# Graph kernel, node stage: sources made by full-precision matmuls on 64 partitions each, and VectorE's products in 20 instructions per tile

## Chip, cores and metric

One core of one Trainium2 chip runs the whole program. The metric is device time in microseconds (us), the median of several executions. Engines are named as in the profile: PE is TensorE, DVE is VectorE, ACT is ScalarE, POOL is GpSimd, SP is the queue that issues most of the transfers.

## The reference

50,000 nodes with 160 features each (64 scalars, and 32 vectors of 3 components), and 50,000 edges. Everything is float32.

```
h   = max(layernorm(x), 0)
# edge stage: a message for every edge, summed over the edges of a node
m0  = s @ Wm_ss * dist + (v . r) @ Wm_vv ...        # s, v: h of the edge's other node
m1  = (s @ Wm_sv) * r + (v @ Wm_vs) * dist ...
agg = segment_sum(concat(m0, m1), row)              # a0: 64 scalars, a1: 32 vectors
# node stage: bilinear in the node's own h (xs, xv) and its sums (a0, a1)
u0 = einsum('nu,nv,uvw->nw',  xs, a0, Wu_ss) + einsum('nui,nvi,uvw->nw',  xv, a1, Wu_vv)
u1 = einsum('nu,nvi,uvw->nwi', xs, a1, Wu_sv) + einsum('nui,nv,uvw->nwi', xv, a0, Wu_vs)
u0 += xs @ Lu_s;  u1 += xv @ Lu_v
out = x + h + concat(u0, u1)
```

(Constant factors are left out.)

## The kernel before

**Two stages.** `edges` runs 100 rounds of 500 edges (and 500 nodes' layernorm), `nodes` runs 100 tiles of T = 500 nodes. All five engines run their own instruction streams and meet at semaphores. Features lie on the partitions, nodes along the free dimension. The edge stage's rounds end in indirect transfers by POOL (L376 gathers, L391 adds the sums to the table `agg`); it also writes h, turned, to DRAM (`hs`, `hv`), and a float32r "high" part and the remainder, the "low" part, of its scalars to `hp` (`ht_high` by ACT L591, `ht_low` by DVE L465, two transfers L322).

**A node tile.** `chunks` is the list of 32 products that DVE makes per tile (L1116), in the order "vsqsvqsqsvssqvss": a "v" is three chunks ("vv", k, c), an "s" two chunks ("sv", k) and ("vs", k), a "q" one chunk ("ss", ...). Each chunk multiplies one PSUM bank of `ring` (500 columns, four banks in turn), broadcast over 2, 3 or 4 blocks, with as many blocks of 500 columns from `s_a`, `v_a` or `v_b`:

- "vv": 12 chunks of 1000 elements per partition into `VP`; POOL then adds their three components (L984, L987).
- "sv" and "vs": 8 + 8 chunks of 1500 elements into `P`.
- "ss": 4 chunks of 2000, 1000, 1000 and 1000 elements into `P`.

For "vv" and "ss" the bank is filled by an ACT copy (`fill`, L1051). For "sv" and "vs" it is a matmul's result (`source`, L1171): the stationary operand is a float32r weight matrix of 128 x 128 in a high and a low half, so two matmuls of 500 columns for each source, over 128 partitions that hold the high and the low part of the moving operand (`h_parts` loaded from `hp`; `parts`, made from the sums in `A` by ACT L1011, POOL L967, PE L1160 and ACT L1033). PE multiplies each P, G and VP by narrow weights (32 output columns, four groups of columns of the array) into the accumulators `U0` and `U1` (L1198, L1214, L1236). A float32 matmul of the code is two MATMUL instructions in the trace. POOL makes eleven products G of 1000 elements (L977), in two buffers.

**Order at the edge of a tile.** PE's `body` begins with the linear term `lin_s` (L1203), which overwrites `U0` and so waits until ACT has copied `U0` of the tile before (`u0_out`, L1082). That copy waits for the last products of POOL to be taken (`taken_g`, `taken_v`). Behind `lin_s` stand, in PE's queue, the sources of chunks 3 and 4, `back(t - 1)` (L1248, L1249: turns the tile before's result, which DVE adds to X in `finish`, L1130), a G product and `lin_v`:

```python
            if not is0(t):
                pe.wait_ge(u0_out, t)
            accumulate(0, u, None)
            ...
                if n + 3 < NCH and chunks[n + 3][0] == "sv":
                    source(t, u, n + 3)
                    source(t, u, n + 4)
```

Engines execute in order. `G_AFTER` and `V_AFTER` give the chunk behind which PE takes each G and VP; three of the four VP are taken in pieces (`rides`) beside the three-group matmuls of "sv" and "vs".

Of the kernel before, what the change touches and what calls it, by code (L numbers as in the profile page):

```python
# [5 lines left out]
F32 = mybir.dt.float32  # L6
# [8 lines left out]
R = 125  # L15
SUB = 4
# [24 lines left out]
HL = 2 * S  # L41


def program(nc, x, src, dst, attr, consts, weights, out):
# [10 lines left out]
    hp = nc.dram_tensor("h_high_low", [NT, 2 * S, T], F32).ap()  # L55
# [13 lines left out]
    with ExitStack() as whole:  # L69
        def keep(name, shape, dt=F32):  # L70
            return whole.enter_context(nc.sbuf_tensor(name, shape, dt))

        ident = keep("ident", [128, 128])
        ident_r = keep("ident_r", [128, 128], F32R)
        w_ss = keep("w_ss", [128, JS * KS, S])
        w_vv = keep("w_vv", [128, JV * KV, S])
        w_sv = keep("w_sv", [128, 2, KW * 128], F32R)
        w_vs = keep("w_vs", [128, 2, KW * 128], F32R)
        sum_w = keep("sum_w", [128, KW, V])
        lin_s = keep("lin_s", [128, 2, 128], F32R)  # L80
        lin_v = keep("lin_v", [128, V])
        back_s = keep("back_s", [128, S])
        back_v = keep("back_v", [128, D])
        with ExitStack() as ctx:
            edge_w = ctx.enter_context(nc.sbuf_tensor("edge_w", [128, 544], F32))
            prepared = setup(nc, ctx, agg, N, consts, weights, ident, ident_r, edge_w, w_ss, w_vv, w_sv, w_vs,
                             sum_w, lin_s, lin_v, back_s, back_v)
            edges(nc, ctx, N, ET, x, x_t, src_col, src_row, dst_col, attr_t, consts, agg, hs, hv, hp, ident,
                  edge_w, prepared)
        with ExitStack() as ctx:  # L90
            nodes(nc, ctx, NT, x_t, agg_t, out_t, hs_rows, hv_rows, hp, bs, bv, ident, ident_r, w_ss, w_vv, w_sv,
                  w_vs, sum_w, lin_s, lin_v, back_s, back_v)


def setup(nc, ctx, agg, N, consts, weights, ident, ident_r, edge_w, w_ss, w_vv, w_sv, w_vs, sum_w,
          lin_s, lin_v, back_s, back_v):

    sv_raw = ctx.enter_context(nc.sbuf_tensor("sv_raw", [128, KW * 128], F32))
    vs_raw = ctx.enter_context(nc.sbuf_tensor("vs_raw", [128, KW * 128], F32))
    lin_raw = ctx.enter_context(nc.sbuf_tensor("lin_raw", [128, 128], F32))  # L100
# [7 lines left out]
    scaled = ctx.enter_context(nc.semaphore("weights_scaled"))  # L108
    high = ctx.enter_context(nc.semaphore("weights_high"))
# [3 lines left out]
             (sv_raw[:, :], weights["w_sv"]), (vs_raw[:, :], weights["w_vs"]),  # L113
             (sum_w[:, :, :], consts["sum_w"]),
             (lin_raw[:, :], weights["lin_s"]), (lin_v[:, :], weights["lin_v"]),
             (lin_s_eye[:, :], consts["lin_s_eye"]), (lin_v_eye[:, :], consts["lin_v_eye"]),
             (back_s[:, :], consts["back_s"]), (back_v[:, :], consts["back_v"])]
    splits = ((lin_raw, lin_s), (sv_raw, w_sv), (vs_raw, w_vs))
# [29 lines left out]
    def scale_node_weights(dve):  # L148
        dve.wait_ge(loaded, 16 * len(loads))
        dve.scalar_tensor_tensor(out=lin_raw[:, :], in0=lin_raw[:, :], scalar=INV8, in1=lin_s_eye[:, :],  # L150
                                 op0=ALU.mult, op1=ALU.add).then_inc(scaled, 1)
# [4 lines left out]
        for raw in (sv_raw, vs_raw):  # L156
            dve.tensor_scalar(raw[:, :], raw[:, :], INV_SQRT2048, None, ALU.mult).then_inc(scaled, 1)

    def high_weights(act):
        act.wait_ge(loaded, 16 * len(loads))  # L160
        act.wait_ge(edge_loaded, 16 * len(edge_loads))
        act.activation(ident_r[:, :], ident[:, :], ACT.Copy)
        for n, (raw, w) in enumerate(splits):
            act.wait_ge(scaled, n + 1)
            act.activation(w[:, 0, :], raw[:, :], ACT.Copy).then_inc(high, 1)

    def low_weights(dve):
        for n, (raw, w) in enumerate(splits):
            dve.wait_ge(high, n + 1)
            dve.tensor_tensor(w[:, 1, :], raw[:, :], w[:, 0, :].bitcast(F32), ALU.subtract)  # L170
# [4 lines left out]
    def table_clear(pool):  # L175
# [3 lines left out]
            high_weights, low_weights, edge_weights_ready, table_clear)  # L179
# [10 lines left out]
def edges(nc, ctx, N, ET, x, x_t, src_col, src_row, dst_col, attr_t, consts, agg, hs, hv, hp, ident, edge_w,  # L190
          prepared):
    (load_edge_weights, load_node_weights, clear_some, pieces, scale_edge_weights, scale_node_weights,
     high_weights, low_weights, edge_weights_ready, table_clear) = prepared
# [21 lines left out]
    ht_high = [sb(f"ht_high{u}", [S, T], F32R) for u in range(2)]  # L215
    ht_low = [sb(f"ht_low{u}", [S, T], F32R) for u in range(2)]
# [36 lines left out]
    low_ready = sem("ht_low_ready")  # L253
# [49 lines left out]
    def _(sp):  # L303
# [10 lines left out]
        def store_turned(n, u):  # L314
# [5 lines left out]
            sp.wait_ge(low_ready, n + 1)  # L320
# [39 lines left out]
        for u in range(2):  # L360
            sp.wait_ge(ht_stored[u], 16 * 7 * ET // 2)
# [57 lines left out]
    def _(dve):  # L419
# [112 lines left out]
        def body(n, v):  # L532
# [23 lines left out]
    def _(act):  # L556
# [65 lines left out]
        def body(n, v):  # L622
# [15 lines left out]
            if isinstance(n, int) and n == 2:  # L638
                high_weights(act)
# [72 lines left out]
def nodes(nc, ctx, NT, x_t, agg_t, out_t, hs_rows, hv_rows, hp, bs, bv, ident, ident_r, w_ss, w_vv, w_sv,  # L712
          w_vs, sum_w, lin_s, lin_v, back_s, back_v):

# [15 lines left out]
    hl = sb("hl", [R, SUB, HL], F32R)  # L730
    st = sb("st", [128, 2, T])

    parts = [sb(f"parts{u}", [128, T], F32R) for u in range(2)]
    h_parts = [sb(f"h_parts{u}", [128, T], F32R) for u in range(2)]
    s_a = [sb(f"s_a{u}", [128, JS, T]) for u in range(2)]
    s_b = sb("s_b", [128, KS, T])
    v_a = [sb(f"v_a{u}", [128, JV, C3, T]) for u in range(2)]
    v_b = [sb(f"v_b{u}", [128, C3, T]) for u in range(2)]
    v_more = sb("v_more", [128, KV - 1, C3, T])
    NP = 3  # L740
    P = [sb(f"P{r}", [128, max(SS_SIZES), T]) for r in range(NP)]
    VP = [sb(f"VP{r}", [128, C3, JV, T]) for r in range(2)]
    G = [sb(f"G{r}", [128, JG, T]) for r in range(2)]
# [5 lines left out]
    NR = 4  # L749
    ring = [ctx.enter_context(nc.psum_tensor(f"ring{r}", [128, 512], F32)) for r in range(NR)]  # L750
# [5 lines left out]
    s_in = [sem(f"s_in{k}") for k in range(KS)]  # L756
    v_in = [sem(f"v_in{u}") for u in range(2)]
    v_more_in = sem("v_more_in")
    hi_ready = sem("hi_ready")
    hl_ready = sem("hl_ready")  # L760
    hl_turned = sem("hl_turned")
    parts_ready = sem("parts_ready")
# [18 lines left out]
    H_LOADS = 16 * (1 + 2 + 1)  # L781
# [7 lines left out]
    def vv(k):  # L789
        return [("vv", k, c) for c in range(C3)]  # L790

    def sv(k):
        return [("sv", k, 0), ("vs", k, 0)]
# [7 lines left out]
    for i, what in enumerate(ORDER):  # L801
        n = ORDER[:i].count(what)
        chunks += vv(n) if what == "v" else sv(n) if what == "s" else [ss[n]]
    NCH = len(chunks)
    assert NCH % NR == 0
# [4 lines left out]
    NCP, NSP = c_before[NCH], NCH - c_before[NCH]  # L810
    last_vv = max(n for n, ch in enumerate(chunks) if ch[0] == "vv")
    last_k0 = max(n for n, ch in enumerate(chunks) if ch[0] == "ss" and ch[1] == 0)
# [21 lines left out]
    for start, name in sorted(((V_AFTER if name[0] == "v" else G_AFTER)[int(name[1:])], name) for name in RIDERS):  # L834
        free = [n for n in range(start, NCH) if chunks[n][0] in ("sv", "vs") and n not in rides][:4]
        assert len(free) == 4
        for i, n in enumerate(free):
            rides[n] = (name[0], int(name[1:]), i)
    for what in "gv":

        done = sorted([(n, m) for n in after for w, m in after[n] if w == what]
                      + [(n - 0.5, rides[n][1]) for n in rides if rides[n][0] == what and rides[n][2] == 3])
# [25 lines left out]
    def _(sp):  # L868
        def load_sums(t):
            if not is0(t):  # L870
                sp.wait_ge(hl_ready, t)
                sp.sem_inc(passed_sp, 1)
# [509 lines left out]
```

## Time and profile before

| | |
|---|---|
| median of 3 runs | 6614.54 us (6612.32 to 6619.99) |
| the profiled execution | 6607.67 us, its span 6605.9 us |
| busy share of the span | PE 90%, DVE 89%, POOL 88%, ACT 43% |
| granted TensorE clock | 0.972 of 2.4 GHz over the span, 1.00 in the node stage |
| edge stage | about 0 to 1780 us, 100 rounds |
| node stage | about 1840 to 6600 us, 100 tiles |
| moved by DMA | 995 MB, mean 151 GB/s |

The profiled execution is one of several and lies 6.9 us below the median of the runs. Its span is the time from the first to the last instruction; 1.8 us of its own time lie around it. A busy share is an average over both stages. Durations of neighbouring instructions on DVE overlap by about 0.08 us, so the distance between two starts is what an instruction costs in a row of them. Ends of matmuls are modelled, their starts are recorded.

### The profile page before, as it was taken

The numbers are of one execution on the slowest core, as the hardware profiler recorded it, in microseconds if no ns is written. First come the engines' busy times: TensorE is split into PE (matmuls) and PEld (weight loads), VectorE is DVE, ScalarE is ACT, GpSimd is POOL, SyncE is SP. The second block draws the span as 40 slices with busy tenths as digits, with TensorE's granted clock in tenths as the row PEclk, the third lists the DMA queues.
The fourth block names the chain that finished last, engine by engine and source line by source line (L and its number), as shares of the span: only waits on it lengthen the run. The fifth ranks groups of instructions, "written<-read, shape, count | busy, mean of one in ns | idle before, by whom it ended". The sixth has DMA issues, their size and how long they took to land.

```text
span 6605.9 us, 128864 instructions
## 1 busy us (share of the span) xinstructions
PE 5968.5 (90%) x40400; PEld 3052.3 (46%) x40400; DVE 5878.4 (89%) x9732; ACT 2823.3 (43%) x5005; POOL 5792.2 (88%) x2829
## 2 busy tenths in 40 slices
PE   3888888888689999999999999999999999999998
PEld 3888888888623333333333333333333333333333
DVE  4777777777589999999999999999999999999998
ACT  3555555555333434343434343433334343434343
POOL 4777777777689999999999999999999999999998
PEclk7999999999899999999999999999999999999999
DMA  7555555555476767767676767676767777676764
GB/s 269 113 109 109 110 109 111 110 108 110 87 174 163 163 163 162 164 161 166 158 168 158 169 157 166 162 164 163 162 162 163 163 162 164 161 166 159 168 158 114
DMA packets 552090, 994.99 MB, mean 151 GB/s; under 512 B 237052, under 2 KB 426092, under 8 KB 535804
## 3 DMA queue, kind: packets, MB, share of 16 engines
q1 hardware_dynamic: 349932, 895.81, 57.5%
q0 software_dynamic: 202000, 97.69, 8.9%
q14 instruction: 135, 1.11, 0.0%
q8 instruction: 23, 0.38, 0.0%
HBM read 771.78 MB, written 220.12 MB: 150 GB/s over the span
## 4 chain that ended last, share of the span: by engine, by line
POOL 47%; issue 23%; PE 1%; POOLq 1%; DMA 0%; SPq 0%; DVE 0%; ACT 0%; ACTq 0%; DVEq 0%
POOL G L977 32%; POOL VP L984 14%; POOL hl L967 1%; POOL VP L987 1%; POOLq L976 0%; PE U L1214 0%; DMA v_more<-sum_vectors 0%; PE U L1198 0%; PE ring L1171 0%; DMA A<-agg 0%; DMA sum_vectors<-st 0%; POOLq L983 0%; POOLq L986 0%; PE prep L1248 0%; POOLq L858 0%
## 5 line engine op out<-in xcount | busy, mean ns | idle before, releaser
L977 POOL TENSOR_TENSOR G<-s_a,s_b 128x1000 f32<-128x1000 f32 x1100 | 2548.2, 2344 | 297.1 <-PE U L1214 275.4
L1198 PE MATMUL U<-P,sum_w 128*32 128x500 f32 x9600 | 1579.0, 588 | 138.7 <-DVE P L1116 138.6
L1116 DVE TENSOR_TENSOR P<-ring,v_b 128x1500 f32<-128x1500 f32 x800 | 1370.3, 1713 | 143.5 <-PE ring L1171 142.6
L1116 DVE TENSOR_TENSOR VP<-ring,v_a 128x1000 f32<-128x1000 f32 x1200 | 1362.1, 1191 | 102.0 <-ACT ring L1051 61.3
L1116 DVE TENSOR_TENSOR P<-ring,v_a 128x1500 f32<-128x1500 f32 x800 | 1368.1, 1710 | 0.0
L1214 PE MATMUL U<-G,w_ss 128*32 128x500 f32 x8800 | 1204.1, 591 | 7.4 <-POOL G L977 1.3
L1236 PE MATMUL U<-VP,w_vv 128*32 128x500 f32 x2400 | 1193.9, 590 | 0.0
L1051 ACT ACTIVATE ring<-v_more 128x500 f32<-128x500 f32 x900 | 532.7, 592 | 1502.3 <-DVE P L1116 1492.1
L391 POOL DMA_INDIRECT agg<-total,to_i x400 | 818.0, 2045 | 271.8 <-DMA agg<-total,to_i 126.6
L987 POOL TENSOR_TENSOR VP<-VP 128x1000 f32<-128x1000 f32 x400 | 935.6, 2339 | 31.4
L984 POOL TENSOR_TENSOR VP<-VP 128x1000 f32<-128x1000 f32 x400 | 938.1, 2345 | 0.0
L1198 PEld LDWEIGHTS U<-P,sum_w 128*32 128x32 f32 x9600 | 309.0, 108 | 1089.8 <-DVE P L1116 738.0
L690 PE MATMUL acc<-msg,same 125*125 125x164 f32 x3200 | 785.0, 400 | 1.1 <-ACT total L610 1.1
L690 PEld LDWEIGHTS acc<-msg,same 125*125 125x125 f32 x3200 | 753.4, 324 | 1.3 <-issue 1.3
L376 POOL DMA_INDIRECT xg<-x,dst_i x400 | 508.4, 1271 | 188.6 <-issue 124.4
L1214 PE MATMUL U<-P,w_ss 128*32 128x500 f32 x4000 | 637.6, 584 | 0.0
L1116 DVE TENSOR_TENSOR P<-ring,s_a 128x1000 f32<-128x1000 f32 (+1 forms) x400 | 580.4, 1451 | 0.0
L1171 PE MATMUL ring<-h_parts,w_sv 128*128 128x500 f32 x1600 | 566.2, 435 | 0.3 <-DVE VP L1116 0.3
L1171 PE MATMUL ring<-parts,w_vs 128*128 128x500 f32 x1600 | 515.7, 403 | 11.2 <-DVE VP L1116 11.2
L676 PE MATMUL lin<-edge_w,turned 128*125 128x256 f32 x800 | 293.5, 452 | 253.2 <-DVE msg L505 252.8
L1171 PEld LDWEIGHTS ring<-h_parts,w_sv 128*128 128x128 f32 x1600 | 246.6, 188 | 501.9 <-DVE VP L1116 246.1
L1214 PEld LDWEIGHTS U<-G,w_ss 128*32 128x32 f32 x8800 | 226.6, 108 | 511.1 <-issue 324.9
(95 smaller groups left out, 7525.1 us busy)
## 6 DMA issues: line engine op xcount, KB each, us to landing
v_more<-sum_vectors SPq DMA_DIRECT2D x400, 562.5 KB, 9.4
s_a<-h_scalars SPq DMA_DIRECT2D x100, 1000.0 KB, 10.0
s_b<-sum_scalars SPq DMA_DIRECT2D x800, 125.0 KB, 4.5
v_a<-h_vectors SPq DMA_DIRECT2D x200, 375.0 KB, 5.1
v_b<-sum_vectors SPq DMA_DIRECT2D x400, 187.5 KB, 5.3
sum_vectors<-st SPq DMA_DIRECT2D x600, 62.5 KB, 1.7
agg<-zeros POOLq DMA_DIRECT2D x25, 1262.5 KB, 40.8
xn<-x SPq DMA_DIRECT2D x100, 312.5 KB
```

What stands on the lines that cost most here:

```text
L376: pool.indirect_dma_start(xg[v][:, a, :], None, x, bass.IndirectOffsetOnAxis(ap=dst_i[v][:, a:a + 1], axis=0))\
L391: pool.indirect_dma_start(agg, bass.IndirectOffsetOnAxis(ap=to_i[u][:, a:a + 1], axis=0), total[u][:, a, 0:D], None, compute_op=ALU.add)\
L690: ins = nc.tensor.matmul(acc[0:R, a, 0:D + SUB], same[u][:, b, a:T:SUB], msg[u][:, b, :], start=(b == 0), stop=(b == SUB - 1))
L977: nc.gpsimd.tensor_tensor(G[(u * NG + g) % 2][:, :, :], s_a[u][:, j0:j0 + JG, :], s_b[:, k, :].unsqueeze(1).broadcast_to((128, JG, T)), AL ...
L984: nc.gpsimd.tensor_tensor(vp[:, 0, :, :], vp[:, 0, :, :], vp[:, 1, :, :], ALU.add)\
L987: nc.gpsimd.tensor_tensor(vp[:, 0, :, :], vp[:, 0, :, :], vp[:, 2, :, :], ALU.add)\
L1051: nc.scalar.activation(ring[n % NR][:, 0:T], frm, ACT.Copy).then_inc(copied, 1)
L1116: nc.vector.tensor_tensor(out, ring[n % NR][:, 0:T].unsqueeze(1).broadcast_to((128, out.shape[1], T)), b, ALU.mult).then_inc(made, 1)
L1171: ins = nc.tensor.matmul(to, w[:, half, 128 * k:128 * k + 128], frm[u][:, :], start=(half == 0), stop=(half == 1))
L1198: return nc.tensor.matmul(to, w, moving, start=start, stop=(at == stops[g] and end))
L1214: ins = nc.tensor.matmul(to, w[:, V * half:V * half + V], p[:, m, :], start=False, stop=(at == stops[m % 2] and m >= size - 2))
L1236: return nc.tensor.matmul(to, w[:, V * half:V * half + V], moving, start=(n == first_ride and not half), stop=(n == last_ride))
```

## The change

Sources. `hp`, `ht_high`, `ht_low`, `h_parts`, `parts`, `hl` and all that makes them go, and so do the low halves of the weights. `w_u` holds the "sv" weights on partitions 0 to 63 and the "vs" weights on 64 to 127, in float32. `sources` makes both sources of a k with one float32 matmul each, over 64 partitions each, into two banks.

Chunks. The sources' two products become one ("svs", k) of 3000 elements over two banks; of a "vv" k, components 0 and 1 become one chunk of 2000 elements over two banks, component 2 stays one of 1000. 20 chunks per tile, in four groups of five: vv (banks 0, 1), vv (bank 2), ss (bank 3), svs (banks 0, 1), svs (banks 2, 3). `v_a` and `v_b` become one tensor `v_ba`. ACT's fills of two banks become one instruction of 1000 elements.

Order. `sources` of chunk 3 stands ahead of the wait for `u0_out` in PE's body. That of chunk 4 stands at n = 2, behind `lin_s`, `back`, G0 and `lin_v`. `lin_s` becomes float32 in four groups of 32 columns. G has three buffers instead of two. Where PE takes G and VP, where ACT doubles `s_a` and turned sums are taken, is listed anew. At the end of a tile PE now takes P of chunk 19, then G10, then the last VP.

```diff
-            for to, frm in ((hp[n, 0:S, :], ht_high[u][:, :]), (hp[n, S:2 * S, :], ht_low[u][:, :])):
-                sp.dma_start(to, frm.bitcast(F32)).then_inc(ht_stored[u], 16)
...
-    ORDER = "vsqsvqsqsvssqvss"
+    GROUP = 5
+    for i in range(KV):
+        chunks += [("vv", i, 0), ("vv", i, 2), ss[i], ("svs", 2 * i, 0), ("svs", 2 * i + 1, 0)]
+    BANKS = [(0, 2), (2, 3), (3, 4), (0, 2), (2, 4)]
+    FREED = [2, 2, 3, 3, 2]
...
-    order_g = ["g", "g", "v", "g", "g", "s", "g", "v", "g", "g", "g", "v", "g", "g", "g", "v"]
-    G_AFTER = [2, 4, 9, 10, 12, 17, 19, 20, 25, 27, 29]
-    V_AFTER = [7, 16, 23, 31]
+    order_g = ["g", "g", "v", "g", "g", "g", "v", "g", "g", "v", "g", "g", "g", "v", "g"]
+    G_AFTER = [1, 2, 5, 6, 7, 10, 11, 14, 15, 17, 19]
+    V_AFTER = [4, 9, 14, 19]
...
-    TURN, HL_TURN = 8, 14
-    DOUBLE = [21, 22, 23, 27, 29]
-    HIGH, TAKE_SUMS, TAKE_PARTS = 5, 12, 20
+    TURN = 6
+    DOUBLE = {13: [0], 14: [1, 2], 18: [3], 19: [4]}
+    TAKE_SUMS = 9
     BACK, FINISH = 0, 4
...
-        def source(t, u, n):
-            for half in range(2):
-                ins = nc.tensor.matmul(to, w[:, half, 128 * k:128 * k + 128], frm[u][:, :],
-                                       start=(half == 0), stop=(half == 1))
+        def sources(t, u, n):
+            k = chunks[n][1]
+            if not (is0(t) and n < 3):
+                pe.wait_ge(made, t * NCH + n - FREED[n % GROUP] + 1)
+            first = BANKS[n % GROUP][0]
+            for side, frm in enumerate((s_a[u][0:S, 0, :], s_b[u][S:2 * S, :])):
+                ins = nc.tensor.matmul(ring[:, first + side, 0:T], w_u[S * side:S * side + S, 128 * k:128 * k + 128],
+                                       frm, start=True, stop=True).then_inc(source_ready, 1)
...
         def body(t, u, last):
-            pe.wait_ge(parts_ready, t + 1)
+            pe.wait_ge(h_ready, (t + 1) * COPIES)
+            pe.wait_ge(s_in[u], (t - u) * 16 + 32)
+            sources(t, u, 3)
             if not is0(t):
                 pe.wait_ge(u0_out, t)
...
-                if n + 3 < NCH and chunks[n + 3][0] == "sv":
-                    source(t, u, n + 3)
-                    source(t, u, n + 4)
+                if n and n % GROUP == 0:
+                    sources(t, u, n + 3)
+                if n % GROUP == 2:
+                    sources(t, u, n + 2)
```

## Rows read from the trace of the kernel before

**Rows 1.** The profile's page: span.

```profile
span 6605.9 us, 128864 instructions
```

**Rows 2.** ACT's copies of U0 (node tiles) and of acc (edge rounds).

```profile
L1082 ACT ACTIVATE u<-U x100: 587/587/590, 1885.5 to 6596.5; 128x500 f32<-128x500 f32 x100
L610 ACT ACTIVATE total<-acc x100: 717/717/721, 130.3 to 1774.5; 125x656 f32<-125x656 f32 x100
```

**Rows 3.** Timeline of DVE, 4022 to 4055 us: start, duration, instructions.

```profile
4024.31 3.40 DVE L1116 TENSOR_TENSOR VP<-ring,v_a 128x1000 f32<-128x1000 f32 x3
4029.14 1.72 DVE L1116 TENSOR_TENSOR P<-ring,v_b 128x1500 f32<-128x1500 f32 x1 [1.43 <-PE ring L1171]
4030.78 1.71 DVE L1116 TENSOR_TENSOR P<-ring,v_a 128x1500 f32<-128x1500 f32 x1
4032.41 0.81 DVE L1130 TENSOR_TENSOR X<-X,prep 125x640 f32<-125x640 f32 x1
4033.13 2.23 DVE L1116 TENSOR_TENSOR P<-ring,s_a 128x2000 f32<-128x2000 f32 x1
4035.31 1.72 DVE L1116 TENSOR_TENSOR P<-ring,v_b 128x1500 f32<-128x1500 f32 x1
...
4051.11 3.41 DVE L1116 TENSOR_TENSOR VP<-ring,v_a 128x1000 f32<-128x1000 f32 x3 [0.41 <-PE U L1236]
```

**Rows 4.** Timeline of PE, ACT and POOL at the edge of a tile.

```profile
4024.45 1.04 PE L1198 MATMUL U<-P,sum_w 128*32 128x500 f32 x6 [0.53 <-DVE P L1116]
4026.01 1.04 PE L1214 MATMUL U<-VP,w_vv 128*32 128x500 f32 x8 [0.53 <-POOL VP L987]
4027.86 0.69 PE L1203 MATMUL U<-h_parts,lin_s 128*128 128x500 f32 x2 [0.80 <-ACT u L1082]
...
4029.30 0.43 PE L1248 MATMUL prep<-back_v,u 128*125 128x160 f32 x2
...
4031.29 1.04 PE L1214 MATMUL U<-G,w_ss 128*32 128x500 f32 x8
...
4033.10 0.73 PE L1171 MATMUL ring<-h_parts,w_sv 128*128 128x500 f32 x2
...
4027.13 0.59 ACT L1082 ACTIVATE u<-U 128x500 f32<-128x500 f32 x1 [3.74 <-PE U L1214]
...
4030.48 2.33 POOL L984 TENSOR_TENSOR VP<-VP 128x1000 f32<-128x1000 f32 x1
...
4035.19 4.65 POOL L977 TENSOR_TENSOR G<-s_a,s_b 128x1000 f32<-128x1000 f32 x2
```

**Rows 5.** Timeline of PE: narrow and full-width matmuls in a row, and the turned sums.

```profile
4000.02 0.59 PE L1198 MATMUL U<-P,sum_w 128*32 128x500 f32 x3
...
4000.44 0.59 PE L1198 MATMUL U<-P,sum_w 128*32 128x500 f32 x3
...
900.01 0.60 PE L676 MATMUL lin<-edge_w,turned 128*125 128x256 f32 x2
900.44 0.43 PE L677 MATMUL prod<-edge_w,turned 128*125 128x160 f32 x2
...
4040.22 0.65 PE L1150 MATMUL prep<-ident,A 125*128 125x125 f32 x4
...
4041.05 0.70 PE L1171 MATMUL ring<-h_parts,w_sv 128*128 128x500 f32 x2
```

**Rows 6.** Groups by line and form, POOL, 2500 to 6300 us.

```profile
L977 POOL TENSOR_TENSOR G<-s_a,s_b 128x1000 f32<-128x1000 f32 x878 | 2034.0, 2344 | 219.8 <-PE U L1214 219.8
L967 POOL TENSOR_TENSOR hl<-A,hl 125x256 fp32r<-125x256 f32 x80 | 59.1, 739 | 0.0
```

**Rows 7.** Groups by line and form, 200 to 1700 us (edge stage).

```profile
L391 POOL DMA_INDIRECT agg<-total,to_i x357 | 729.6, 2044 | 210.2 <-DMA agg<-total,to_i 122.3 <-issue 84.8 <-ACT total L610 3.2
L465 DVE TENSOR_TENSOR ht_low<-ht,ht_high 64x500 fp32r<-64x500 f32 x89 | 58.9, 662 | 0.0
```

**Rows 8.** Busy time by window, edge stage: each engine, granted clock, DMA share, GB/s.

```profile
130.00:1700.00 1570.00, 1388.92 (x7529) 1323.06 (x7529) 1219.71 (x6020) 891.88 (x2164) 1235.30 (x745) 0.94 0.57 110
```

More of the change, by code:

```diff
@@ L155, in scale_node_weights @@
         dve.tensor_scalar(w_vv[:, :, :], w_vv[:, :, :], INV_SQRT3 * INV32, None, ALU.mult)
[L156 to L170, printed above, removed]
+        dve.tensor_scalar(w_u[:, :], w_u[:, :], INV_SQRT2048, None, ALU.mult)
     def edge_weights_ready(pe):
@@ L748, in nodes @@
     U1 = ctx.enter_context(nc.psum_tensor("U1", [128, 512], F32))
-    NR = 4
-    ring = [ctx.enter_context(nc.psum_tensor(f"ring{r}", [128, 512], F32)) for r in range(NR)]
+    ring = ctx.enter_context(nc.psum_tensor("ring", [128, 4, 512], F32))
     prep = ctx.enter_context(nc.psum_tensor("prep", [128, 2, 512], F32))
@@ L810, in nodes @@
     NCP, NSP = c_before[NCH], NCH - c_before[NCH]
+    assert NPC % NP == 0
     last_vv = max(n for n, ch in enumerate(chunks) if ch[0] == "vv")
[L812 removed]
     vv_at = [max(n for n, ch in enumerate(chunks) if ch[:2] == ("vv", k)) for k in range(KV)]
@@ L834, in nodes @@
     for start, name in sorted(((V_AFTER if name[0] == "v" else G_AFTER)[int(name[1:])], name) for name in RIDERS):
-        free = [n for n in range(start, NCH) if chunks[n][0] in ("sv", "vs") and n not in rides][:4]
+        free = [(n, side) for n in range(start, NCH) if chunks[n][0] == "svs" for side in range(2)
+                if (n, side) not in rides][:4]
         assert len(free) == 4
-        for i, n in enumerate(free):
-            rides[n] = (name[0], int(name[1:]), i)
+        for i, slot in enumerate(free):
+            rides[slot] = (name[0], int(name[1:]), i)
     for what in "gv":
         done = sorted([(n, m) for n in after for w, m in after[n] if w == what]
-                      + [(n - 0.5, rides[n][1]) for n in rides if rides[n][0] == what and rides[n][2] == 3])
+                      + [(slot[0] - 0.5, rides[slot][1]) for slot in rides
+                         if rides[slot][0] == what and rides[slot][2] == 3])
         assert [m for _, m in done] == list(range(NG if what == "g" else KV))
@@ L998, in body @@
                     add_components(t, n)
-                elif not last:
-                    split(t + 1)
         tiles(pool, body)
@@ L1200, in accumulate @@
             if kind == "lin_s":
-                for half in range(2):
-                    ins = nc.tensor.matmul(U0[:, 0:T], lin_s[:, half, :], h_parts[u][:, :],
-                                           start=(half == 0), stop=False)
+                for q in range(4):
+                    ins = nc.tensor.matmul(U0[V * q:V * q + V, 0:T], lin_s[:, V * q:V * q + V], s_a[u][:, 0, :],
+                                           start=True, stop=False)
             elif kind == "lin_v":
                 for c in range(C3):
-                    ins = add(2 + c, lin_v[:, :], v_a[u][:, 0, c, :])
+                    ins = add(2 + c, lin_v[:, :], v_ba[u][:, 1, c, :])
             elif kind in ("ss", "ss_g", "vv"):
@@ L1235, in ride @@
             to = (U0 if half else U1)[C3 * V:C3 * V + V, 0:T]
-            return nc.tensor.matmul(to, w[:, V * half:V * half + V], moving, start=(n == first_ride and not half),
-                                    stop=(n == last_ride))
+            ins = nc.tensor.matmul(to, w[:, V * half:V * half + V], moving, start=(n == first_ride and not half),
+                                   stop=(n == last_ride))
+            if piece == 3:
+                ins.then_inc(taken_g if what == "g" else taken_v, 1)
         def back(t):
@@ L1293, in body @@
                     turn_sums(t + 1)
-                if n == HL_TURN and not last:
-                    turn_hl(t + 1)
         turn_sums(0)
-        turn_hl(0)
         tiles(pe, body)
```

286 lines of the change are left out of this document (107 added, 179 removed).

## The prediction

> **What bounds the kernel now.** I read first how the span divides. The starts of ACT's copies of U0 give the tile's period, (6596.5 - 1885.5) / 99 = 47.59 us, and the copies of acc that of an edge round, 16.61 us [rows 2]. Nearly all of the change lies in the tiles: 0.1 us of a tile is 10 us of the whole.
>
> Then DVE's timeline, for what a tile costs it. Three instructions of 1000 elements last 3.40 us together, less 0.08 of overlap is 1.107 each; one of 1500 is 1.63 from start to start, `finish` 0.72, one of 2000 2.18 [rows 3]. That is 0.521 us for each block of 500 and 0.065 for each instruction. A tile has 82 blocks in 32 instructions: 82 x 0.521 + 32 x 0.065 + 0.73 = 45.5 us. The rest of 47.59 are waits, and the same timeline shows them: 1.43 (some 1.5 between starts) in front of the first P of a tile, for a source of PE, and 0.41 (0.5) for the VP buffer at 4051.11 [rows 3]. 45.5 + 1.5 + 0.5 = 47.5.
>
> PE's timeline shows why the source is late. The tile's last DVE product has ended at 4024.4. PE takes it (4024.45), waits for POOL's last VP and takes that (4026.01, 1.04 long), ACT copies U0 (4027.13), `lin_s` starts at 4027.86, the sources only behind it [rows 4]. So the wait is a chain PE, ACT, PE, not PE's load. POOL has 2.75 us per tile of waiting (219.8 / 80) [rows 6], so its own work, with the 0.74 of `hl`, is 44.8 us, and is not the bound either. In the edge stage POOL's waits end in the landing of its own scatters, 122 us of 1500, and 3 us with ACT [rows 7].
>
> **DVE, part by part.** The same 82 blocks in 20 instructions: 82 x 0.521 + 20 x 0.065 + 0.73 = 44.75 us, 0.78 less. The trace has no product over two banks or of 3000 elements. Below, the overhead saved is the 0.78; above, a 3000-element instruction costs the 0.02 more that the one of 2000 shows over the line (2.18 against 2.15), on 12 instructions 0.25. I take 0.78, since 1000 and 1500 lie on one line.
>
> **POOL and ACT.** POOL loses `hl`, 0.74 [rows 6], and falls to 44.1: below DVE. The third G buffer moves its wait; a G is 2.32, two adds 4.71 [rows 4]. ACT loses two copies per tile and some starts of instructions. At 43% busy that is hidden by DVE's products; uncovered it would be worth under 1 us.
>
> **PE: cost of the new sources.** Narrow float32 matmuls run four column groups at a time, in steps of 0.42 (4000.02 to 4000.44), two steps for the two instructions of a matmul [rows 5]. At full width, two instructions of 256 columns take 0.43 [rows 5], so two of 500 take 0.84. Of a pair on 64 partitions each the trace shows nothing. Lower bound 0.84, if the two run beside each other as column groups do. Upper bound 1.68, one after the other. Before, a pair of sources (four float32r matmuls) cost about 0.9. I take 0.84: eight instructions of four column groups take 1.04, end included, where four steps of 0.42 for two groups alone would already be 1.68 [rows 4], so groups of the array do work at once, each with both of its instructions.
>
> The Trainium skill, TensorEngine Tiling (Array Packing), Tiling Modes, lists 64 x 128 as two independent tiles; by it the pair costs 0.84 as well. It also says that a change of tiling mode drains the engine. From the G at 4031.29 to the sources at 4033.10 are 1.81 us for four steps of 0.42 [rows 4], so a change costs about 0.11 here. Before and after there are about as many, so it leaves the sum alone.
>
> **PE: order at the tile's edge.** T is the start of the first product of the next tile, when the last product (chunk 19) is just done.
>
> - Chunk 19's P: both sides, four steps, from T + 0.14 to T + 1.84 (before: two steps, 4024.45).
> - G10, then the last VP, two steps each: to T + 3.51, ends at T + 3.68. On POOL, VP 3 can start when g9 is made, about T - 6.6, so it ends at T - 1.9 and G10 at T + 0.4: neither is late.
> - Sources of chunk 3: 0.11 + 0.86, to T + 4.48, visible to DVE 0.3 later. DVE wants them after 2.15 + 1.11 + 2.17 = T + 5.43. In time, so the old 1.5 us wait goes.
> - ACT's copy at T + 3.74, `lin_s` 0.73 later (4027.13 to 4027.86 [rows 4]), so T + 4.58 once the sources are through; two steps, to T + 5.44.
> - `back` (4029.30 to 4031.29, 2.0 [rows 4]): to T + 7.55. G0 and `lin_v`: 1.81 with the change of mode, to T + 9.35.
> - Sources of chunk 4: 0.47 + the last matmul's 0.59 + 0.13 to DVE: T + 10.5.
>
> DVE wants chunk 4 at 5.43 + 3.19 = T + 8.6. **It waits 1.9 us.** What the first sources gain by standing ahead of `lin_s`, the second lose behind `back`, G0 and `lin_v`. Queued behind that wait on DVE are `finish` and the 15 other products; PE, which is next in line, is then late itself for a few us.
>
> The rest of the tile, step by step: chunk 8's sources start when chunk 5 is made and arrive 0.9 before they are wanted; chunk 9's follow G2, G3 and the turned sums (0.83, 4040.22 to 4041.05 [rows 5]) with 0.4 to spare; chunks 13 and 14 have 0.9 or more, 18 has 0.4. VP buffers come free 0.9 or more ahead (the 0.5 us wait goes). POOL waits about 0.2 for the buffer of G10.
>
> **Sum.** 44.75 + 1.9 = 46.65 us per tile against 47.59: -0.94, times 99 is -93 us.
>
> **Edge stage.** DVE loses 0.66 a round [rows 7], ACT one copy, SP two stores of 125 KB. POOL is bound there by its transfers and their landings; DVE and ACT hide behind them. Lower bound 0; upper bound all the landing waits, 122 / 1500 of 1644 us = 134 us. The stores are 250 KB of the 110 GB/s x 16.6 us = 1830 KB of a round [rows 8], 14%, so I take 14% of the waits, some 15 us.
>
> Against the profiled execution (span 6605.9 [rows 1], 1.8 around it): 6607.7 - 93 - 15 = 6500. The runs' median lies 6.9 above it: **6507 us**.
>
> **Rivals.**
>
> *The two sides run one after the other* (1.68 a pair). Both pairs in the chain at the tile's edge come 0.84 later, 1.7 together; the margins of 0.4 at chunks 9 and 18 and that of chunk 14 turn into waits of 1.3, 0.4 and 0.4. 46.65 + 3.8 = 50.5, +2.9 a tile, 6890 us: slower. It decides from some 0.45 us extra a pair. For it: no row has such a pair. Against: the column groups. 0.12.
>
> *Three steps instead of two.* If matmuls start strictly in the order high, low, high, low, the second side's first runs beside the first side's second: 1.26 a pair. Chain +0.84, chunk 9 late by 0.4: 47.9 a tile, 6625 to 6645 us. Against: eight narrow instructions in 1.04 instead of five steps, 2.1 [rows 4]; unless they are put into another order for the column groups only. 0.10. The Trainium skill, TensorE: Matmul & The Clock Gate, Part 3, says that matmuls start and end in strict program order; by that rule this rival would hold wherever the order is so, and the rows do not show the order.
>
> *Coarser hand-overs cost more.* 3000-element chunks leave PE two margins of 0.4; a G or VP of POOL late by 1 us, or longer loads, make two waits of about 0.5: 47.6 a tile, 6560 to 6620, about as before. For it: everything in PE's queue waits for DVE or POOL somewhere. 0.12.
>
> *The wait for chunk 4 is hidden as well*, if the chain is shorter than I make it: DVE alone, 44.75, -2.84 a tile, 6320 us. Against: each term of the chain has its row. 0.06.
>
> **How the numbers follow.** My forecast has 0.60; its own range is 6455 to 6570 (0.3 us in the chain, 0.25 of long instructions, 0 to 40 us in the edges). The range 6440 to 6645 adds the three-step and hand-over cases; left out are the serial case, the hidden wait and the tails, some 0.2. A measurement of this kernel tells 0.2%, 13 us, from no change. Faster: 0.60 x 0.98, 0.06, and just over half of the hand-over case, 0.71. Within 0.2%: 0.07. Slower: serial, most of three steps, and tails, 0.22.
>
> **What the changed profile would show.** A period of 46.6 between copies of U0; DVE's 3000-element products 3.19 apart; a DVE wait of 1.9 for `ring` at chunk 4 and none at chunk 3; the two sides' matmuls starting within hundredths of each other and two steps 0.42 apart; POOL's wait under 0.5 a tile; edge rounds of 16.4 to 16.6. I am wrong if the sides start 0.84 apart, if DVE waits at chunks 8, 9 or 18, or if PE reaches chunk 4's sources before T + 8.

## The result and the profile after

The changed kernel took 6554.83 us (median of 4 runs) against 6613.43 us for the kernel before: a ratio of 0.9917, 95% interval 0.9902 to 0.9931. It is faster by 0.8%; the forecast was 6507 us, 1.6%. The profiled execution took 6555.4 us, where 6500 had been forecast for a profiled one.

ACT's copies of U0 give the tile's period and its copies of acc the edge round, as in [rows 2]:

```profile
L996 ACT ACTIVATE u<-U x100: 587/587/590, 1892.5 to 6544.2; 128x500 f32<-128x500 f32 x100
L565 ACT ACTIVATE total<-acc x100: 717/717/719, 127.3 to 1781.9; 125x656 f32<-125x656 f32 x100
```

A tile takes (6544.2 - 1892.5) / 99 = 46.99 us, 0.60 less than before (forecast: 0.94 less, 46.65). An edge round takes 16.71 us, 0.10 more (forecast: 0.15 less). 99 x 0.60 = 59 us gained, less some 7 us by which the node stage starts later, is the 52 us of the two spans.

DVE's timeline at the edge of a tile, as [rows 3] (start, duration). T is 4003.11:

```profile
4003.11 3.34 DVE L1031 TENSOR_TENSOR VP<-ring,v_ba 128x2000 f32<-128x2000 f32 x2
4006.37 2.23 DVE L1031 TENSOR_TENSOR P<-ring,s_a 128x2000 f32<-128x2000 f32 x1
4008.51 3.27 DVE L1031 TENSOR_TENSOR P<-ring,v_ba 128x3000 f32<-128x3000 f32 x1
4013.85 3.28 DVE L1031 TENSOR_TENSOR P<-ring,v_ba 128x3000 f32<-128x3000 f32 x1 [2.06 <-PE ring L1069]
4017.05 0.81 DVE L1037 TENSOR_TENSOR X<-X,prep 125x640 f32<-125x640 f32 x1
```

The old wait in front of the first sources' product is gone (chunk 3 follows without a gap), and a wait of 2.06 us stands in front of chunk 4, whose product starts at T + 10.74. A 3000-element product costs 3.20 from start to start (4013.85 to 4017.05). From 2500 to 6300 us this is the only wait of DVE that the list of waits shows (total, times, longest):

```profile
DVE P L1031 <- PE ring L1069: 166.4, 81, 2.1
```

That is 2.05 in each of the 81 tiles. One smaller delay stands at chunk 10. Chunks 8 and 9 start at 4022.14 and chunk 10 at 4028.61, 6.47 later, where the two products alone take 6.38, as in the next group (4032.98 to 4039.36):

```profile
4022.14 6.46 DVE L1031 TENSOR_TENSOR P<-ring,v_ba 128x3000 f32<-128x3000 f32 x2
4028.61 3.35 DVE L1031 TENSOR_TENSOR VP<-ring,v_ba 128x2000 f32<-128x2000 f32 x2
```

PE and ACT in the same stretch, as [rows 4]:

```profile
4006.74 0.68 PE L1069 MATMUL ring<-s_a,w_u 64*128 64x500 f32 x1
4006.74 0.68 PE L1069 MATMUL ring<-s_b,w_u 64*128 64x500 f32 x1
4007.26 0.58 PE L1069 MATMUL ring<-s_a,w_u 64*128 64x500 f32 x1
4007.27 0.58 PE L1069 MATMUL ring<-s_b,w_u 64*128 64x500 f32 x1
4007.78 1.04 PE L1100 MATMUL U<-s_a,lin_s 128*32 128x500 f32 x8
4008.75 0.54 PE L1154 MATMUL prep<-back_v,u 128*125 128x160 f32 x2
...
4010.86 1.04 PE L1111 MATMUL U<-G,w_ss 128*32 128x500 f32 x8
4011.72 1.01 PE L1095 MATMUL U<-v_ba,lin_v 128*32 128x500 f32 x6
4012.66 0.68 PE L1069 MATMUL ring<-s_a,w_u 64*128 64x500 f32 x1
...
4013.70 1.05 PE L1111 MATMUL U<-P,w_ss 128*32 128x500 f32 x8
...
4006.88 0.59 ACT L996 ACTIVATE u<-U 128x500 f32<-128x500 f32 x1 [2.55 <-PE U L1111]
```

The first four rows are one pair of sources: both sides' first instructions start at 4006.74, both sides' second ones at 4007.26 and 4007.27. The two halves of the array work at once, in two steps. Then comes the queue that chunk 4's sources stand in: `lin_s`, `back` (2.11 long), G0, `lin_v`, sources at 4012.66.

### The profile page after: what moved, and what is told of

Its sections match the earlier page's. It is cut to its first block, busy times and chain, and to the rows that moved or that the text cites. A ratio compares the mean times of both kernels' runs of the same rounds, so it can differ in the third digit from the quotient of the medians.

```text
span 6553.5 us, 122582 instructions
## 1 busy us (share of the span) xinstructions
PE 5809.3 (89%) x40600; PEld 2793.1 (43%) x40600; DVE 5739.8 (88%) x8428; ACT 2599.4 (40%) x4301; POOL 5721.8 (87%) x2729
## 4 chain that ended last, share of the span: by engine, by line
PE 29%; DVE 24%; issue 18%; DVEq 1%; DMA 0%; SPq 0%; ACT 0%; ACTq 0%
DVE P L1031 15%; PE U L1111 9%; DVE VP L1031 8%; PE U L1095 6%; PE ring L1069 6%; PE prep L1154 2%; PE U L1100 1%; DVE X L1037 1%; PE prep L1155 1%; PE prep L1057 1%; PE prep L1059 1%; DVEq L1007 0%; DMA v_more<-sum_vectors 0%; DVEq L1022 0%; PE U L1140 0%
## 5 line engine op out<-in xcount | busy, mean ns | idle before, releaser
L1031 DVE TENSOR_TENSOR P<-ring,v_ba 128x3000 f32<-128x3000 f32 x800 | 2594.7, 3275 | 204.6 <-PE ring L1069 204.6
L911 POOL TENSOR_TENSOR G<-s_a,s_more 128x1000 f32<-128x1000 f32 x1100 | 2545.9, 2341 | 54.9 <-DMA s_more<-sum_scalars 34.7
L1095 PE MATMUL U<-P,sum_w 128*32 128x500 f32 x9600 | 1476.8, 586 | 322.1 <-DVE P L1031 308.7
L1031 DVE TENSOR_TENSOR VP<-ring,v_ba 128x2000 f32<-128x2000 f32 (+1 forms) x800 | 1336.8, 1713 | 61.3 <-ACT ring L971 59.9
L971 ACT ACTIVATE ring<-v_more 128x1000 f32<-128x1000 f32 x600 | 480.1, 800 | 1498.8 <-DVE P L1031 1482.7
L1069 PE MATMUL ring<-s_a,w_u 64*128 64x500 f32 x1600 | 882.8, 632 | 80.1 <-DVE VP L1031 80.1
L1069 PE MATMUL ring<-s_b,w_u 64*128 64x500 f32 x1600 | 882.8, 632 | 0.0
L1069 PEld LDWEIGHTS ring<-s_a,w_u 64*128 64x128 f32 x1600 | 235.7, 185 | 687.8 <-DVE VP L1031 397.1
L1111 PE MATMUL U<-P,w_ss 128*32 128x500 f32 x4000 | 502.0, 592 | 0.0
L971 ACT ACTIVATE ring<-v_ba 128x1000 f32<-128x1000 f32 x200 | 160.0, 800 | 672.3 <-DVE P L1031 667.9
## 6 DMA issues: line engine op xcount, KB each, us to landing
v_ba<-h_vectors SPq DMA_DIRECT2D x200, 375.0 KB, 10.5
```

What stands on the lines that cost most here:

```text
L911: nc.gpsimd.tensor_tensor(G[g % NB][:, :, :], s_a[u][:, j0:j0 + JG, :], s_more[:, k - 1, :].unsqueeze(1).broadcast_to((128, JG, T)), ALU.m ...
L971: nc.scalar.activation(banks(n), frm, ACT.Copy).then_inc(copied, 1)
L1031: nc.vector.tensor_tensor(out, banks(n).unsqueeze(2).broadcast_to((128, end - first, repeats, T)), b, ALU.mult).then_inc(made, 1)
L1069: ins = nc.tensor.matmul(ring[:, first + side, 0:T], w_u[S * side:S * side + S, 128 * k:128 * k + 128], frm, start=True, stop=True).then_i ...
L1095: return nc.tensor.matmul(to, w, moving, start=start, stop=(at == stops[g] and end))
L1111: ins = nc.tensor.matmul(to, w[:, V * half:V * half + V], p[:, m, :], start=False, stop=(at == stops[m % 2] and m >= size - 2))
```

## The experiments

The experiments ran in three groups. Each group has its own runs of the kernel before, so ratios are compared; the changed kernel's own is 0.9917, and 0.9914 when it ran again. The period of a tile is worked out each time from ACT's copies of U0, as above, and a wait per tile is its total divided by the number of tiles.

**Chunk 4's sources ahead of `back`** (c4_first).

```diff
-                if n % GROUP == 2:
+                if n == 0:
+                    sources(t, u, 4)
+                if n > 2 and n % GROUP == 2:
                     sources(t, u, n + 2)
```

> The changed kernel with one pair moved: the sources of chunk 4 stand behind lin_s and ahead of back, G0 and lin_v. Theory (order): DVE's wait of 2.1 us at chunk 4 goes, but PE still has back, G0, lin_v and three P to do, so about 0.85 us comes back at chunk 8, 0.6 at chunk 9 and 0.3 at chunk 10: a period of 46.4 to 46.6 us against 46.99, some 50 us less, 6505 us. Rival (PE's load, whatever the order): the 2.1 us come back in full later in the tile, 6555 us. Second rival (nothing comes back): 44.9 us, 6345 us.

Measured: 6511.95 us, ratio 0.9843 (0.9827 to 0.9860), 46.48 us a tile. DVE's timeline of this kernel (chunks 8, 9 and 10):

```profile
4004.23 3.28 DVE L1031 TENSOR_TENSOR P<-ring,v_ba 128x3000 f32<-128x3000 f32 x1 [0.68 <-PE ring L1069]
4008.08 3.28 DVE L1031 TENSOR_TENSOR P<-ring,v_ba 128x3000 f32<-128x3000 f32 x1 [0.57 <-PE ring L1069]
4011.59 3.35 DVE L1031 TENSOR_TENSOR VP<-ring,v_ba 128x2000 f32<-128x2000 f32 x2 [0.23 <-PE U L1140]
```

One wait of 2.06 has become three of 1.5 together, at the places and of about the sizes that the order of PE's queue gives. PE has the same matmuls as in the changed kernel; only their order differs. The expectation held.

**Chunk 3's sources behind `lin_s`** (c3_behind_lin), where the kernel before had them.

```diff
-            sources(t, u, 3)
             if not is0(t):
                 pe.wait_ge(u0_out, t)
             accumulate(t, 0, u, None)
+            sources(t, u, 3)
```

> The changed kernel with the sources of chunk 3 put back behind lin_s and the wait for U0. Theory (the chain that ends in chunk 4's sources sets the period): DVE now waits 1.3 to 1.4 us at chunk 3 and that much less at chunk 4, whose sources come 0 to 0.2 us earlier, since lin_s no longer stands behind a pair: period 46.8 to 47.0, 0 to 20 us less than 6555. Rival (the old wait at the first sources was removed by putting them ahead, and that is what gained): 1.35 us a tile come back, 6690 us.

Measured: 6640.01 us, ratio 1.0049 (1.0032 to 1.0065), 47.86 us a tile, 0.87 more. The theory missed. Waits of DVE in this kernel, 2500 to 6300 us (total, times, longest):

```profile
DVE P L1031 <- PE ring L1069: 226.9, 160, 1.6
```

DVE now waits twice a tile, 2.8 us in all (226.9 / 80). I had taken chunk 4's sources to arrive no later. They arrive 0.87 later: PE was idle while ACT copied U0, and the pair (1.04) had run in that gap; behind `lin_s` it lengthens the chain, less the some 0.17 by which `lin_s` starts earlier. The rival did not hold in full either: the first pair's place does gain, but 0.87 and not its 1.35.

**Each pair made twice** (pairs_twice).

```diff
+            for side, frm in enumerate((s_a[u][0:S, 0, :], s_b[u][S:2 * S, :])):
+                nc.tensor.matmul(ring[:, first + side, 0:T], w_u[S * side:S * side + S, 128 * k:128 * k + 128],
+                                 frm, start=True, stop=True)
```

> The changed kernel with each pair of source matmuls made twice into the same banks (same result). It gives the price of PE time in the sources, as if the two sides ran one after the other. Theory: 0.84 us a pair; 1.7 us more in the chain at the tile's edge, and the margins at chunks 8, 9, 14 and 18 turn into waits: a period of 50.5 to 51.2 us, 6900 to 6970 us. Rival (PE has room, only the chain counts): 48.7 us, 6725 us.

Measured: 6983.60 us, ratio 1.0558 (1.0537 to 1.0579), 51.32 us a tile, a little above the range expected. One doubled pair of this kernel, the rows of `s_a` and `lin_s` behind them:

```profile
4003.32 0.68 PE L1069 MATMUL ring<-s_a,w_u 64*128 64x500 f32 x1
...
4003.85 0.58 PE L1069 MATMUL ring<-s_a,w_u 64*128 64x500 f32 x1
...
4004.27 0.58 PE L1072 MATMUL ring<-s_a,w_u 64*128 64x500 f32 x1
...
4004.68 0.58 PE L1072 MATMUL ring<-s_a,w_u 64*128 64x500 f32 x1
...
4005.20 1.04 PE L1103 MATMUL U<-s_a,lin_s 128*32 128x500 f32 x8
```

It takes 1.88 us where a single pair takes 1.04. So 0.84 us more in each of eight pairs, 6.7 us of PE's time, cost 4.3 us of the period. The serial rival, had it held, would have made the change a loss of some 5.6%.

**DVE's products in 32 instructions again** (split_products): each product of two banks in two, the hand-over behind the second.

```diff
+            for q in range(end - first):
+                ins = nc.vector.tensor_tensor(
+                    out[:, q:q + 1], banks(n)[:, q:q + 1].unsqueeze(2).broadcast_to((128, 1, repeats, T)),
+                    b[:, q:q + 1], ALU.mult)
+            ins.then_inc(made, 1)
```

> The changed kernel with DVE's products of two banks made in two instructions each, 32 a tile as before the change; hand-overs stay as they are. Theory: 0.065 us each; the two ahead of the wait at chunk 4 are hidden in it, the other ten lie on DVE's part of the loop: +0.65 us a tile, some 64 us more, 6619 us. Rival (PE sets the pace, DVE's instructions are hidden): no change, 6555 us.

Measured: 6613.90 us, ratio 0.9998 (0.9988 to 1.0008), 47.52 us a tile, 0.54 more. The wait at chunk 4 is 1.93 instead of 2.05, because the two extra instructions ahead of it hide in it, and the 0.09 at chunk 10 is gone (the starts are 6.50 apart there, which four products of 1500 elements take by themselves). So joining the instructions is worth 0.54 us a tile here, some 53 us.

**Every pair as early as its banks allow** (ahead).

```diff
-                if n and n % GROUP == 0:
-                    sources(t, u, n + 3)
-                if n % GROUP == 2:
-                    sources(t, u, n + 2)
+                if n % GROUP == 4 and n + 4 < NCH:
+                    sources(t, u, n + 4)
+                if n % GROUP == 0:
+                    sources(t, u, n + 4)
...
-    G_AFTER = [1, 2, 5, 6, 7, 10, 11, 14, 15, 17, 19]
+    G_AFTER = [1, 2, 5, 8, 9, 10, 11, 14, 15, 17, 19]
-    TURN = 6
+    TURN = 5
```

> The changed kernel with every pair of sources issued as soon as its banks are free, ahead of the P product that PE would otherwise take first: chunk 4's ahead of back, 8's, 13's and 18's ahead of the P before, 9's, 14's and 19's one product earlier; the turned sums and two G are moved by one to two places. Theory (order sets the period, PE has 4 us of room): waits at chunks 4, 8, 9 and 10 all but go, DVE alone sets the period, 44.9 to 45.3 us against 46.99: 6345 to 6390 us. Rival (PE's load comes back somewhere, as in the run with chunk 4's pair ahead): 46.0 us or more, 6455 us or more.

Measured: 6639.77 us, ratio 1.0042 (1.0026 to 1.0059), 47.81 us a tile. Slower than the changed kernel, and than the one before. Waits of this kernel, 2500 to 6300 us:

```profile
PEld ring L1069 <- DVE VP L1031: 528.9, 238, 3.3
PE ring L1069 <- DVE VP L1031: 313.8, 159, 2.4
POOL G L911 <- PE U L1111: 268.8, 221, 1.9
DVE VP L1031 <- PE U L1140: 136.5, 180, 1.1
DVE P L1031 <- PE ring L1069: 69.7, 62, 1.2
```

PE now stands in front of `sources` until DVE has freed the banks (up to 2.4 us; its weight loads, the rows PEld, up to 3.3), and what is queued behind is late: G buffers for POOL, VP buffers for DVE.

That is only half of it. The granted clock of this node stage is 0.97, where it is 1.00 in the changed kernel, and its tiles are of two kinds. Two that follow each other (busy time of PE, PEld, DVE, ACT, POOL, granted clock, DMA share, GB/s):

```profile
3138.05:3184.59 46.54, 42.27 (x328) 13.40 (x330) 45.01 (x23) 16.86 (x22) 43.82 (x20) 1.00 0.68 155
3184.59:3232.76 48.17, 43.90 (x328) 13.64 (x330) 45.10 (x23) 16.86 (x21) 43.83 (x20) 0.96 0.72 161
```

In the second tile, behind 2.39 us in which PE stood idle, the clock is granted at 1.2 GHz from about 3219.4 to 3222.8, and narrow matmuls start 0.83 or 0.84 apart instead of 0.42:

```profile
3218.57 0.68 PE L1069 MATMUL ring<-s_a,w_u 64*128 64x500 f32 x1 [2.39 <-DVE VP L1031]
...
3219.72 1.05 PE L1095 MATMUL U<-P,sum_w 128*32 128x500 f32 x3
...
3220.55 1.05 PE L1095 MATMUL U<-P,sum_w 128*32 128x500 f32 x3
...
3221.39 1.05 PE L1095 MATMUL U<-P,sum_w 128*32 128x500 f32 x3
```

Behind it DVE waits 1.17 us for sources and 1.07 for a VP buffer (0.69 in the first tile). The list of waits has 62 of these waits for sources in some 80 tiles: three tiles of four are of the second kind. Counting from start to start, the first tile has waits of DVE of 1.8 us in all, the second 1.6 more.

So this run shows two things. At full clock the order itself makes a tile of 46.54, which is 0.45 less than in the changed kernel, though 1.2 or more above what I expected: I had reckoned whether the sources come early enough, not who waits behind them. The idle times of PE that it leaves come before the stretches at 1.2 GHz, and these turn the gain into a loss of 0.8. In the first tile the same idle time (1.55 and 2.39 us, as in the second) was followed by no such stretch; what decides between the two, no run shows.

**Two G buffers** (two_g): `NB = 2`.

> The changed kernel with two G buffers as before the change. POOL waits 2.6 us a tile for the first VP products, so it has room. Theory (third buffer buys little): POOL waits more for a G buffer, period 46.99 to 47.2 us, 6555 to 6575 us. Rival (POOL's buffers were what made it late, 2.75 us a tile before): 48 us or more, 6655 us.

Measured: 6607.50 us, ratio 1.0004 (0.9995 to 1.0014), 47.56 us a tile, 0.57 more. POOL's waits, first in the changed kernel:

```profile
POOL VP L918 <- DVE VP L1031: 211.9, 162, 1.5
POOL G L911 <- PE U L1111: 16.5, 81, 0.2
```

and with two buffers:

```profile
POOL G L911 <- PE U L1111: 279.3, 160, 2.3
```

The 2.6 us that POOL waits for DVE's products look like room, but with two buffers POOL waits 3.5 us for PE instead, and its last G comes late at the very place where the chain to U0 starts (PE waits 0.37 us for it): DVE's wait at chunk 4 grows from 2.05 to 2.55. The expectation was too low by 0.4 us.

**Only the order, in the kernel before** (before_sources_ahead): its sources of chunks 3 and 4 ahead of the wait for U0.

```diff
+            source(t, u, 3)
+            source(t, u, 4)
             if not is0(t):
                 pe.wait_ge(u0_out, t)
             accumulate(0, u, None)
...
-                if n + 3 < NCH and chunks[n + 3][0] == "sv":
+                if n and n + 3 < NCH and chunks[n + 3][0] == "sv":
```

> The kernel before with its first two sources (chunks 3 and 4) put ahead of the wait for U0, and nothing else of the change. Theory (PE's idle time for ACT's copy is free for them): DVE's wait of 1.5 us at the first sources shrinks to about 0.2, 46.3 us a tile against 47.59, some 130 us less, 6485 us: more than the whole change. Rival (the later queue gives it back): 47.1 us or more, 6565 us or more.

Measured: 6527.23 us, ratio 0.9874 (0.9857 to 0.9890), 46.74 us a tile, 0.84 less. Waits of DVE for sources and for a P buffer, 2500 to 6300 us:

```profile
DVE P L1116 <- PE ring L1171: 6.7, 40, 0.2
DVE P L1116 <- PE U L1198: 32.6, 82, 0.4
```

The wait at the first source shrinks from 1.44 (115.2 / 80) to at most 0.2, but 0.4 us come back as a wait of DVE for a P buffer, which the 46.3 expected had left out. These two moved lines alone gain more than the whole change.

**Only the third G buffer, in the kernel before** (before_three_g).

```diff
+    NB = 3
-    G = [sb(f"G{r}", [128, JG, T]) for r in range(2)]
+    G = [sb(f"G{r}", [128, JG, T]) for r in range(NB)]
```

> The kernel before with three G buffers, and nothing else of the change. In the changed kernel the third buffer is worth 0.57 us a tile. Theory (POOL's 2.75 us wait for a G buffer made its last VP late, and that VP starts the chain to the first sources): the wait goes, PE's idle time ahead of the last VP (0.5 us) too, 47.0 to 47.1 us a tile, 6560 us. Rival (POOL catches up anyway): 47.5 us, 6608 us.

Measured: 6536.84 us, ratio 0.9892 (0.9876 to 0.9909), 46.84 us a tile, 0.74 less, somewhat more than expected. The wait at the first source falls from 1.44 to 0.70:

```profile
DVE P L1121 <- PE ring L1176: 57.1, 81, 0.7
```

**The edge stage as before, in the changed kernel** (edges_as_before), and the two kernels once more (after_again, before_again).

```diff
+            for to, frm in ((hp[n, 0:S, :], ht_high[u][:, :]), (hp[n, S:2 * S, :], ht_low[u][:, :])):
+                sp.dma_start(to, frm.bitcast(F32)).then_inc(ht_stored[u], 16)
...
+            nc.vector.tensor_tensor(ht_low[u][:, :], ht[u][0:S, 0, :], ht_high[u][:, :].bitcast(F32),
+                                    ALU.subtract).then_inc(low_ready, 1)
...
+            nc.scalar.activation(ht_high[u][:, :], tr[0:S, 0, 0:T], ACT.Copy).then_inc(ht_ready, 1)
```

> The changed kernel, its edge stage as before the change: ht_high, ht_low and their two stores are made again (nothing reads them). Theory A (the removed work was hidden and the edge round varies by itself, 16.60 to 16.93 us among five profiles of one and the same edge stage): round within that spread, 6550 to 6565 us. Theory B (the lighter edge stage is slower): a round of 16.6, 10 to 15 us less, 6542 us. Theory C (the prediction's 15 us): 6570 us, a round of 16.9.

> The changed kernel itself, beside the others on one chip: 6555 us, tile 46.99 us. If the edge round varies by itself, it will differ from 16.71 us by up to 0.2 us; if it is fixed by the kernel, it is 16.7 again.

> The kernel before, unchanged, for its edge round: nine profiles of other kernels show 16.55 to 16.93 us a round where nothing in that stage differs. If the change left the edge stage as it was, this one lies in the same band; 16.61 and 16.64 are known for this form of the stage.

Measured: edges_as_before 6548.36 us, ratio 0.9906 (0.9889 to 0.9922); after_again 6546.13 us, 0.9914 (0.9897 to 0.9931); before_again 6609.85 us, one run. Copies of acc in the profiles of edges_as_before, after_again and before_again:

```profile
L583 ACT ACTIVATE total<-acc x100: 717/717/721, 125.1 to 1772.1; 125x656 f32<-125x656 f32 x100
```

```profile
L565 ACT ACTIVATE total<-acc x100: 717/717/718, 125.6 to 1763.9; 125x656 f32<-125x656 f32 x100
```

```profile
L610 ACT ACTIVATE total<-acc x100: 717/717/721, 129.8 to 1777.8; 125x656 f32<-125x656 f32 x100
```

Rounds of 16.64, 16.55 and 16.65 us. The changed kernel's own edge stage gives 16.71 in one profile and 16.55 in the next, and 16.60 to 16.93 in the seven other kernels that share it. The lighter stage brings no gain that these profiles could show. The five profiles of the old form lie at 16.58 to 16.65, the nine of the new one at 16.72 in the mean; whether the new form is slower by some 0.1 us a round stays open.

**Only the first two groups of chunks reordered** (first_group), on what the runs above had shown.

```diff
+                if n == 0:
+                    sources(t, u, 4)
+                if n == 4:
+                    sources(t, u, 8)
-                if n and n % GROUP == 0:
+                if n > 5 and n % GROUP == 0:
                     sources(t, u, n + 3)
-                if n % GROUP == 2:
+                if n > 2 and n % GROUP == 2:
                     sources(t, u, n + 2)
...
-    G_AFTER = [1, 2, 5, 6, 7, 10, 11, 14, 15, 17, 19]
+    G_AFTER = [1, 2, 5, 7, 10, 10, 11, 14, 15, 17, 19]
-    TURN = 6
+    TURN = 8
-    TAKE_SUMS = 9
+    TAKE_SUMS = 12
```

> The changed kernel with chunk 4's sources ahead of back, chunk 8's ahead of the P of chunk 4, and, in the first two groups of chunks only, G3, G4, the turned sums and ACT's copies of them one to three places later; groups three and four keep their order. Theory (the queue between T and chunk 9 is all that costs; the slower run with every pair ahead lost its time by VP products taken late): waits at chunks 4, 8, 9 and 10 of 0.3 us in all, 44.9 to 45.4 us a tile, 6345 to 6400 us. Rival (PE's backlog comes back at other chunks): 46.0 us or more, 6455 us or more.

The expectation puts the time lost in `ahead` down to VP products taken late; the part of the lower clock in it is shown above.

Measured: 6329.02 us, ratio 0.9574 (0.9558 to 0.9590): 4.3% faster than the kernel before and 3.5% faster than the changed one. Its copies of U0, and busy times in the node stage (PE, PEld, DVE, ACT, POOL, granted clock, DMA share, GB/s):

```profile
L996 ACT ACTIVATE u<-U x100: 587/588/592, 1887.7 to 6316.3; 128x500 f32<-128x500 f32 x100
```

```profile
1900.00:6240.00 4340.00, 4131.88 (x31635) 1308.71 (x31631) 4339.94 (x2039) 1639.83 (x2037) 4254.45 (x1845) 1.00 0.78 167
```

44.73 us a tile, and DVE is busy for 4339.94 of 4340.00 us. That is DVE's own work of 44.75 us as the prediction had summed it: the waits are gone, and PE, with the same matmuls, had the room (4131.88 us busy, 95%). The time is slightly better than expected.

## Why the prediction was right, and where it was off

The direction and the mechanism held: the old wait went, and a new one of about the forecast size stood where it was forecast. The gain was half the forecast one. The 6555 us lie near the upper end of the forecast's own range (6455 to 6570), and the time alone would not tell them from the hand-over rival, which began at 6560; the trace does.

- **DVE's work.** Right. 44.75 us was forecast, and the kernel without waits takes 44.73. No extra for products over two banks or of 3000 elements: they stand 3.19 to 3.20 apart. Of the 0.78 saved, 0.54 shows, since some 0.13 hides in the wait at chunk 4 and 0.09 went to chunk 10.
- **The pair of sources works at once.** Right, by the starts at 4006.74 and 4007.26. The serial rival is out, and so is that of three steps; the run with pairs made twice shows that the first would have decided the sign. The starts come in the order first, first, second, second; whether PE's queue holds the four instructions in this order, the rows do not show. The Trainium skill, TensorEngine Tiling (Array Packing), Tiling Modes, lists the two tiles of 64 x 128 as independent; the trace agrees.
- **The wait moves from chunk 3 to chunk 4.** Right in place, and its cause is shown by moving the pair: chunk 4's wait went at once. Its size was off by 0.2. The term "sources of chunk 4: T + 10.5" measured T + 10.74. Chunk 3's pair takes 1.04 up to the start of `lin_s`, not 0.96. `back` takes 2.11 instead of 2.0 when it follows a narrow matmul. From its start to DVE's, chunk 4's pair took the 1.19 forecast. The first step of a pair is 0.52, where two steps of 0.42 had been forecast. The change of mode had been read as about 0.11 from 1.81 less four steps of 0.42; that difference is 0.13.
- **The rest of the tile.** Margins were forecast at chunks 8, 9, 13, 14 and 18, and no wait appeared there, so the rival of coarser hand-overs did not hold. At chunk 10 a margin of 0.9 or more was forecast for the VP buffer; DVE starts 0.09 us late there. With the 0.25 at chunk 4 the period came out 0.34 above the forecast, 34 us of the whole.
- **POOL's waits.** Wrong, without cost. Under 0.5 us a tile was forecast; POOL waits 2.8 (2.6 for DVE's products, 0.2 for a G buffer). The prediction's own numbers would have told it: 46.65 of the period less 44.1 of POOL's work leave some 2.5.
- **The edge stage.** Wrong. 15 us were to be gained, and none were. The step that failed took the removed stores' 14% of the bytes for 14% of POOL's waits for landings. Those were 122 us of 1500 before, and 138 and 121 in the two profiles of the changed kernel. The round differs by 0.17 us between two executions of the changed kernel, and the first profile lay 0.10 above that of before. That is the other 22 us. The two together, 56 us, are the distance of the profiled execution from its forecast (6500); the medians are 48 apart.
- **The rival of a hidden wait** had 6320 us and a chance of 0.06 for this kernel, rightly low. As a version of its own it measured 6329 us.

What the sum did not show is how little of the parts is left. Third buffer 0.57, first pair ahead 0.87 and joined instructions 0.54, each measured by undoing it, add to 1.98 us a tile. The change gained 0.60. Parts that act on one chain need not add up, and what took back the rest no run takes apart. The traces show a longer way from T to chunk 4's sources (chunk 19's P now four steps instead of two, G10 behind it, `lin_s` at T + 4.67 against T + 3.55); that it is the cause is argued, not shown.

## What to carry to other kernels

When a wait moves in an in-order queue, follow the queue to the next thing that the bounding engine needs. Work that fills a neighbour's latency can be worth more than a cheaper instruction: here the place of one pair in PE's idle time while ACT copies gave 0.87 us, and twelve instructions less on DVE 0.54.

Before an instruction that has to wait is put earlier, list what stands behind it and who needs that, and look at the granted clock of the run. With all pairs early, tiles at full clock gained 0.45 us, and tiles with a stretch at 1.2 GHz made the whole 0.8 slower. Putting two pairs early, with a few G products and the turned sums later, gained 2.25 at full clock.

An engine's waiting time is not its room: POOL waited 2.6 us a tile, and taking away one buffer still cost 0.57.

## What the runs showed of the hardware

- Two float32 matmuls of 64 x 128 on the two halves of the partitions, into two banks, start within 0.01 us of each other; a pair of 500 columns takes 1.04 us from its first start to that of a narrow matmul behind it.
- The first and the last step beside a change of tiling take longer. In a doubled pair the four steps were 0.53, 0.42, 0.41 and 0.52 us.
- With all pairs early, PE stood idle up to 2.4 us in front of its sources. In some three tiles of four the granted clock was then at 1.2 GHz for a stretch, and at 2.4 GHz for the rest; such a tile took 48.17 us, one without 46.54. Over the stage that is 0.97 in the mean. In the changed kernel it was 1.00.
- DVE's overhead of 0.065 us an instruction holds from 1000 to 3000 elements, and for operands over two banks.
